# Conditional mixing and quantised feed-forward: two tiles mixed at once on 32x32 squares, with loads, row products and scales rearranged

## The diff under test

From tile 2 on tiles are mixed in pairs. The even tile of a pair uses the four squares on the diagonal of the array, as before; the odd tile uses four other squares: input rows of quarter m+1 and output rows of quarter m. For that the odd tile's x is loaded once more, moved by 32 rows (`x_turned`), its attention columns are placed accordingly (`places`, in place of an identity and a zeroed `attT`), and its bias is copied into `turned_bias`; its straight copy is loaded at the end and used by the residual. Loads of the mixing weights, b2 and the identities are issued by ScalarE; the gate and up weights are loaded earlier. VectorE splits the mixing weights before `attT` is copied, takes one part of the splitting of the down weights, and GpSimd the other, between its first row products. GpSimd forms the row products of a tile in two instructions with the product of the intermediate between them. VectorE's two scale instructions are put between the others of a step.

```diff
+    PAIRED = 2
+    PAIRS = (T - PAIRED) // 2
-        attT = sb("attT", [STACK, G, QUAD], BF16)
+        attT = sb("attT", [STACK, P], BF16)
+        turned_bias = sb("turned_bias", [P, PAIRS])
+        x_turned = sb("x_turned", [P, PAIRS, H])
+        def second(c):
+            return c >= PAIRED and c % 2 == 1
         def bias_of(c):
-            return blocks[:, C, c:c + 1]
+            n = (c - PAIRED) // 2
+            return turned_bias[:, n:n + 1] if second(c) else blocks[:, C, c:c + 1]
+        def quarter(m):
+            return slice(m * C, (m + 1) * C)
 # SyncE
             def load_x(t):
+                if second(t):
+                    n = (t - PAIRED) // 2
+                    sp.dma_start(x_turned[C:, n, :], x_tiles[t][:P - C]).then_inc(x_turned_in[n], 16)
+                    sp.dma_start(x_turned[:C, n, :], x_tiles[t][P - C:]).then_inc(x_turned_in[n], 16)
+                else:
+                    load_x_straight(t)
             sp.dma_start(cond[:], cond_pack).then_inc(cond_in, 16)
-            sp.dma_start(mix[:], mix_stack).then_inc(mix_in, 16)
-            sp.dma_start(b2_sb[:], b2).then_inc(b2_in, 16)
-            sp.dma_start(eyes[:], ident).then_inc(eye_in, 16)
             sp.dma_start(wd[:, 0], w_down.rearrange("(c p) n -> p c n", p=P)).then_inc(wd_in, 16)
             sp.dma_start(row_sb[:, 0:H], rows[:, 0:H]).then_inc(swd_in, 16)
+            load_wgu(0)
             load_x(0)
-            load_wgu(0)
+            load_wgu(1)
             sp.dma_start(row_sb[:, H:3 * H], rows[:, H:3 * H]).then_inc(inv_in, 16)
             load_x(1)
-            load_wgu(1)
             load_x(2)
             load_x(3)
             sp.dma_start(row_sb[:, 3 * H:], rows[:, 3 * H:]).then_inc(glu_rows_in, 16)
             for t in range(4, T):
                 load_x(t)
+            for t in range(PAIRED + 1, T, 2):
+                load_x_straight(t)
 # GpSimd
             pool.wait_ge(swd_in, 16)
+            pool.wait_ge(mix_step, 4)
             for i in range(IC):
                 nc.gpsimd.tensor_tensor(wd[:, 0, i, :], wd[:, 0, i, :], swd, ALU.mult).then_inc(wd_scaled, 1)
-            pool.wait_ge(wd_scaled, 1)
-            split_wd(nc.gpsimd, 1, 0).then_inc(wd_split_pool, 1)
-            pool.wait_ge(wd_split_dve, 1)
-            split_wd(nc.gpsimd, 2, 1).then_inc(wd_split_pool, 1)
+            def split_wd_again(i):
+                pool.wait_ge(wd_split_dve, i + 1)
+                split_wd(nc.gpsimd, 2, i).then_inc(wd_split_pool, 1)
+            def weigh_half(c, half):
+                return nc.gpsimd.tensor_tensor(xs[:, c % XS_BUFS, half], y[:, c % Y_BUFS, :], inv_gu[:, half], ALU.mult)
...
-                        nc.gpsimd.tensor_tensor(xs[:, c % XS_BUFS], y[:, c % Y_BUFS, :].unsqueeze(1).broadcast_to((P, 2, H)),
-                                                inv_gu, ALU.mult).then_inc(xs_done, 1)
-                    if c == 2:
-                        split_wgu()
+                    weigh_half(c, 0).then_inc(xs_gate_done, 1)
                 if has(s, "xi"):
                     smooth_inter(s - LAG["xi"])
+                if has(s, "xs"):
+                    weigh_half(s - LAG["xs"], 1).then_inc(xs_done, 1)
+                if s in (1, 2):
+                    split_wd_again(s - 1)
+                if s == 2:
+                    split_wgu()
 # ScalarE
+            act.dma_start(mix[:], mix_stack).then_inc(mix_in, 16)
+            act.dma_start(b2_sb[:], b2).then_inc(b2_in, 16)
+            act.dma_start(eyes[:], ident).then_inc(eye_in, 16)
...
-            sum_low_halves(0)
+            for n in range(WGU_LOADS):
+                sum_low_halves(n)
             act.wait_ge(blocks_done, 3)
...
             evict_y(1)
-            sum_low_halves(1)
             act.wait_ge(flag_mm, 1)
             nc.scalar.copy(split_flag[:].bitcast(F32), flag_ps).then_inc(flag_done, 1)
+            evict_y(2)
             rscales_ready(act, 0)
             quantise(0, 0, qg_done)
             quantise(0, 1, qu_done)
-            evict_y(2)
             evict_y(3)
 # VectorE
             split_mix(once, 0)
+            split_mix(once, 1)
...
-            split_mix(once, 1)
             dve.wait_ge(mix_step, 1)
             split_mix(twice, 0)
...
-            dve.wait_ge(attT_mm, 1)
-            dve.wait_ge(attT_zeroed, 1)
-            nc.vector.tensor_copy(attT[:, :, 0:T], attT_ps.rearrange("p (t s) -> p s t", s=G)).then_inc(attT_done, 1)
             dve.wait_ge(mix_step, 2)
             split_mix(twice, 1)
+            dve.wait_ge(attT_mm, 1)
+            nc.vector.tensor_copy(attT[:], attT_ps).then_inc(attT_done, 1)
...
+            for m in range(G):
+                nc.vector.tensor_copy(turned_bias[quarter(m), :],
+                                      blocks[quarter((m + 1) % G), C, PAIRED + 1:T:2]).then_inc(bias_turned, 1)
-            dve.wait_ge(wd_scaled, 2)
-            split_wd(nc.vector, 1, 1).then_inc(wd_split_dve, 1)
+            dve.wait_ge(wd_scaled, IC)
+            for i in range(IC):
+                split_wd(nc.vector, 1, i).then_inc(wd_split_dve, 1)
...
-            dve.wait_ge(wd_split_pool, 1)
-            split_wd(nc.vector, 2, 0).then_inc(wd_split_dve, 1)
...
-                scale_slot(s - LAG["scale"])
                 if has(s, "up"):
                     up(s - LAG["up"])
+                scale_up(s - LAG["scale"])
                 if has(s, "inter"):
                     wait_tile(dve, up_done, s - LAG["inter"])
                     clip(s - LAG["inter"])
+                invert(s - LAG["scale"])
                 if has(s, "res"):
                     add_x(s - LAG["res"])
 # TensorE
+            def mix_pair(c):
+                n = (c - PAIRED) // 2
+                pe.wait_ge(x_in[c], 16)
+                pe.wait_ge(x_turned_in[n], 2 * 16)
+                wait_tile(pe, y_done, c - 1)
+                for m in range(G):
+                    nc.tensor.matmul(mix_ps[0][quarter(m), :], blocks[quarter(m), 0:C, c], x_sb[quarter(m), c, :],
+                                     start=True, stop=True)
+                    next_m = quarter((m + 1) % G)
+                    last = nc.tensor.matmul(mix_ps[1][quarter(m), :], blocks[next_m, 0:C, c + 1], x_turned[next_m, n, :],
+                                            start=True, stop=True)
+                last.then_inc(mix_done, 2)
...
                     if s == AHEAD + 1:
-                        mix_tile(s)
+                        mix_pair(s)
...
-                    if has(s, "mix") and s > AHEAD:
-                        mix_tile(s - LAG["mix"])
+                    if has(s, "mix") and s > AHEAD + 1 and s % 2:
+                        mix_pair(s - LAG["mix"])
...
             mix_tile(0)
             mix_tile(1)
-            mix_tile(2)
...
-            mix_tile(AHEAD)
+            mix_pair(PAIRED)
```

More of the change, by code:

```diff
@@ L86, in adaln_ffn_kernel @@
         mix = sb("mix", [STACK, MIX_WIDTH])
-        eyes = sb("eyes", [P, 2 * P], U16)
+        eyes = sb("eyes", [P, ident.shape[1]], U16)
         eye16 = eyes[:, 0:P].bitcast(FP16)
-        eye_bf = eyes[0:B, P:P + B].bitcast(BF16)
+        places = eyes[0:B, P:2 * P].bitcast(BF16)
         wgu = sb("wgu", [P, PARTS, HC, 2 * I])
@@ L153, in adaln_ffn_kernel @@
         logit_ps = bank[0:B, 2, 0:K]
-        attT_ps = bank[0:STACK, 1, 128:128 + B // 2].bitcast(BF16)
+        attT_ps = bank[0:STACK, 1, 128:128 + P]
         flag_ps = bank[0:1, 7, 0:1]
@@ L178, in adaln_ffn_kernel @@
         blocks_done = sem("blocks_done")
-        attT_zeroed = sem("attT_zeroed")
+        bias_turned = sem("bias_turned")
+        x_turned_in = [sem(f"x_turned_in_{n}") for n in range(PAIRS)]
         first_mixed = sem("first_mixed")
         first_y = sem("first_y")
-        second_xs = sem("second_xs")
         second_amax = sem("second_amax")
@@ L200, in adaln_ffn_kernel @@
         xs_done = sem("xs_done")
+        xs_gate_done = sem("xs_gate_done")
         xs_up_done = sem("xs_up_done")
@@ L284, in load_x, with load_x_straight @@
             def load_x(t):
+                if second(t):
[4 more added lines that the diff above has]
+                    load_x_straight(t)
+            def load_x_straight(t):
                 sp.dma_start(x_sb[:, t, :], x_tiles[t]).then_inc(x_in[t], 16)
@@ L322, in _ @@
             nc.gpsimd.memset(amax[:], 1.0).then_inc(amax_set, 1)
-            nc.gpsimd.memset(attT[:], 0.0).then_inc(attT_zeroed, 1)
             pool.wait_ge(wd_in, 16)
             pool.wait_ge(swd_in, 16)
+            pool.wait_ge(mix_step, 4)
             for i in range(IC):
                 nc.gpsimd.tensor_tensor(wd[:, 0, i, :], wd[:, 0, i, :], swd, ALU.mult).then_inc(wd_scaled, 1)
-            pool.wait_ge(wd_scaled, 1)
-            split_wd(nc.gpsimd, 1, 0).then_inc(wd_split_pool, 1)
-            pool.wait_ge(wd_split_dve, 1)
-            split_wd(nc.gpsimd, 2, 1).then_inc(wd_split_pool, 1)
             pool.wait_ge(inv_in, 16)
+            def split_wd_again(i):
```

(57 more changed lines are left out.)

## The computation

```python
h = gelu(embedding @ W0 + b0); h = gelu(h @ W1 + b1)          # 64 samples
att = softmax(h @ W2 + b2)                                    # 64 x 8
agg_w = einsum('bk,koi->boi', att, weight)                    # a 32x32 matrix per sample
y = einsum('boi,bih->boh', agg_w, x) + (att @ bias_k)[..., None]   # x: 64 x 32 x 512
y = y.reshape(2048, 512).astype(bfloat16)
qg, sg = quant(y * inv_gate); qu, su = quant(y * inv_up)      # by row: amax / 127, round
inter = silu((qg @ w_gate.T) * sg * s_wgate) * ((qu @ w_up.T) * su * s_wup)   # 256 wide
qi, si = quant(clip(inter, -10, 10).astype(bfloat16) * inv_inter)
out = x + (qi @ w_down.T) * si * s_wdown                      # 2048 x 512
```

## Where the time went without the edit

| | |
|---|---|
| time, median of 3 runs | 94.15 us (94.05 to 94.67) |
| the profiled execution | 93.7 us, span 91.9 us |
| PE busy | 76.6 us (83%) |
| DVE busy | 75.4 us (82%) |
| ACT busy | 68.8 us (75%) |
| POOL busy | 59.2 us (64%) |
| chain that ended last, by engine | PE 46%, DVE 22%, POOL 9%, issue 9%, DMA 5%, ACT 3% |
| DMA | 11.92 MB, HBM read 7.59 MB, written 4.19 MB |

### Its profile

One profiled execution on the slowest core, in us unless ns is written; L12 is line 12 of the kernel. 1 busy time (PEld: TensorE's weight loads), 2 busy tenths in 40 slices (PEclk: granted clock), 3 DMA queues, 4 the chain that ended last, 5 costly groups with the idle time before them and its releaser, 6 DMA issues.

```text
span 91.9 us, 1733 instructions
## 1 busy us (share of the span) xinstructions
PE 76.6 (83%) x549; PEld 37.5 (41%) x556; DVE 75.4 (82%) x163; ACT 68.8 (75%) x127; POOL 59.2 (64%) x59
## 2 busy tenths in 40 slices
PE   3998589779785899999999999999969779897830
PEld 1432131143223363636546363644636446442310
DVE  2068979889698879999998999999899999798840
ACT  6187333895998998998999899899978898833300
POOL 2002975859999997987979798797979353420000
PEclk9999999999999999999999999999999999999998
DMA  1999999999000003032030303113030320300372
GB/s 34 259 334 350 366 408 398 387 386 359 30 0 0 0 4 118 7 114 87 27 114 0 114 4 121 76 38 114 0 114 0 121 93 21 114 4 0 118 279 74
DMA packets 6490, 11.92 MB, mean 130 GB/s; under 512 B 752, under 2 KB 1264, under 8 KB 6480
## 3 DMA queue, kind: packets, MB, share of 16 engines
q1 hardware_dynamic: 6480, 11.79, 36.0%
HBM read 7.59 MB, written 4.19 MB: 128 GB/s over the span
## 4 chain that ended last, share of the span: by engine, by line
PE 46%; DVE 22%; POOL 9%; issue 9%; DMA 5%; ACT 3%; POOLq 1%; SPq 0%; DVEq 0%
PE bank L710 14%; PE bank L753 13%; PE bank L771 9%; DMA mix<-mix_stack 5%; PE bank L724 4%; POOL xs L373 4%; DVE amax L613 4%; DVE mix L532 3%; DVE amax L504 3%; POOL xs L371 2%; PE bank L734 2%; DVE bank L509 2%; DVE glu L499 2%; PE bank L804 2%; DVE res L521 2%
## 5 line engine op out<-in xcount | busy, mean ns | idle before, releaser
L373 POOL TENSOR_TENSOR xs<-y,row_sb 128x1024 f32<-128x1024 bf16 x14 | 30.5, 2182 | 1.0 <-ACT y L407 1.0
L753 PE MATMUL bank<-wd,qiT 128*128 128x512 bf16 x83 | 21.5, 388 | 3.1 <-ACT qiT L436 2.1
L410 ACT ACTIVATE xs<-xs,rscales 128x512 f32<-128x512 f32 x32 | 21.4, 722 | 1.6 <-DVE rscales L495 1.6
L710 PE MATMUL bank<-x_sb,blocks 32*32 32x512 f32 (+1 forms) x136 | 19.0, 650 | 0.4 <-DVE blocks L563 0.4
L771 PE MATMUL bank<-wgu,qT 128*128 128x256 bf16 x128 | 17.1, 275 | 1.9 <-ACT qT L453 1.1
L613 DVE TENSOR_REDUCE amax<-xs 128x2 f32<-128x1024 f32 x14 | 16.9, 1208 | 0.0
L349 POOL TENSOR_TENSOR glu<-glu,row_sb 128x256 f32<-128x256 f32 x15 | 10.9, 727 | 7.6 <-ACT glu L431 7.6
L771 PEld LDWEIGHTS bank<-wgu,qT 128*128 128x128 bf16 x128 | 12.0, 96 | 8.8 <-ACT qT L453 2.9
L753 PEld LDWEIGHTS bank<-wd,qiT 128*128 128x128 bf16 x90 | 7.6, 96 | 18.0 <-ACT qiT L436 10.3
L453 ACT ACTIVATE qT<-bank 128x1024 bf16<-128x1024 f16 x14 | 14.2, 1015 | 0.0
L354 POOL TENSOR_TENSOR xi<-inter,row_sb 128x256 f32<-128x256 bf16 x15 | 10.1, 676 | 4.3 <-DVE inter L514 4.3
(11 more groups left out here) (70 smaller groups left out, 73.5 us busy)
## 6 DMA issues: line engine op xcount, KB each, us to landing
x_sb<-x SPq DMA_DIRECT2D x16, 256.0 KB, 9.4
out<-res SPq DMA_DIRECT2D x15, 256.0 KB, 2.0
wgu<-w_gate_up SPq DMA_DIRECT2D x2, 512.0 KB, 7.2
wd<-w_down SPq DMA_DIRECT2D x1, 512.0 KB, 5.1
row_sb<-rows SPq DMA_DIRECT2D x1, 512.0 KB, 7.2
mix<-mix_stack SPq DMA_DIRECT2D x1, 396.0 KB, 4.2
row_sb<-rows SPq DMA_DIRECT2D x1, 384.0 KB, 8.9
row_sb<-rows SPq DMA_DIRECT2D x1, 256.0 KB, 5.2
```

The lines of the kernel that those rows point to most:

```text
L373: nc.gpsimd.tensor_tensor(xs[:, c % XS_BUFS], y[:, c % Y_BUFS, :].unsqueeze(1).broadcast_to((P, 2, H)), inv_gu, ALU.mult).then_inc(xs_done, 1)
L410: nc.scalar.activation(xs[:, c % XS_BUFS, half, :], xs[:, c % XS_BUFS, half, :], ACT.Copy, bias=ROUND_MAGIC, scale=gu_scale(rscales, c, ha ...
L710: last = nc.tensor.matmul(mixed[quarter, :], blocks[quarter, 0:C, c], x_sb[quarter, c, cut], start=True, stop=True)
L753: last = nc.tensor.matmul(down_bank(c), qiT[:, c % 2, i, :], top_half(wd[:, n, i]), start=(n == 0 and i == 0), stop=(n == PARTS - 1 and i ...
```

## Measured

Change in run time: +6.5%.

The kernel became slower: 100.55 us against 94.31 us for the kernel before beside it, a ratio of 1.065 (95% interval 1.0598 to 1.0703). The profiled execution took 100.69 us with a span of 97.6 us.

A forecast was written before the change was run, and what follows sets the result against it. TensorE was taken to set the middle's pace, VectorE once mixing ends. 94.15 - 3.1 (nine middle tiles) - 0.2 (VectorE-bound tiles behind) + 0.2 (start) = 91.1 us, range 89.3 to 93.6.

The forecast's parts named there:

- with the two small scale instructions moved between others it no longer stands still for their results, and I take it to about 3.65: Middle of the kernel, VectorE: no more standing for the scale instructions' results, its pace going from 3.82 to about 3.65 us.
- a pair of tiles costs little more than one tile does now, so about 0.45 us per tile goes: Mixing on TensorE mid-kernel: second four squares run beside the first, 0.45 us less per tile, from 4.04 to about 3.6.
- The forecast of 3.7 us a tile: Middle of the kernel: TensorE, VectorE and GpSimd at about 3.6 with some waits; 4.04 to 3.7 saves 3.1 us.
- The start, taken as nearly even: Start of the kernel: earlier splitting of the mixing weights against added GpSimd work and an earlier load; 0.2 us worse.
- The strongest way to the other side in the prediction: Mixing: squares sharing rows take turns, pace stays 4.04, start loses about 1.2 us: 95.4 us; over 1% slower, 0.08.

## Afterwards

### Why the prediction was wrong

The prediction said 91.1 us (89.3 to 93.6), faster; measured were 100.55 us, 6.2 us more than before.

The main cause is the place of VectorE's two scale instructions, and the step that failed is the sentence "with the two small scale instructions moved between others it no longer stands still for their results, and I take it to about 3.65". It looked at what VectorE does between two instructions and not at who waits for their result. The scales of tile c+2 release ScalarE's quantising and with it all of TensorE's transposes, gate and up products of that tile. The change put them behind VectorE's up product of tile c, which waits for GpSimd's glu product (the silu of the gate times a row of scales). That closed a ring over all four engines: glu of c, up, scale, reciprocal, quantise, transpose, gate and up product of c+2, silu, glu of c+2. It takes 8.46 us for two tiles in the changed kernel, where the kernel before took 8.07. With the two scale instructions alone put back the kernel took 95.76 us, 1.0251 of before in place of 1.065; the late scales alone in the old kernel took 97.25 us, 1.0393. That is (1.065 - 1.0251) x 94.31 = 3.8 us by undoing it and 0.0393 x 93.48 = 3.7 us by doing it alone, of the 6.2.

More than half of that is lost between the row maxima of tile 2 and tile 4: 10.34 us in the changed kernel, 8.08 with the scales put back; 7.18 in the kernel before, 9.34 there with late scales alone. In the changed kernel GpSimd reached its first glu product at 26.32 us, and VectorE stood 2.20 us for it with the row maximum of tile 2 over since 24.92. TensorE stood behind, and its granted clock was 0.60 between 30 and 34 us; with the scales put back it was 1.00 there. The runs do not part what the waits cost from what the slower clock behind them cost.

The second step that failed is the gain itself, "a pair of tiles costs little more than one tile does now, so about 0.45 us per tile goes". Its first half is right: a pair took 1.05 us, one tile 1.02. But the mean per tile is not what TensorE's steps see. One step of two carries the whole 1.05 us and the next carries none. With the scales and the start put back (the start is the order of the loads and the places of the splits of the weights), the first took 4.28 us and VectorE waited in it for TensorE; the second took 3.83, in which VectorE had no waits, and its own pace of 3.82 had been in the trace of the kernel before. Their sum, 8.11 us, is that of the kernel before, 8.07. TensorE did not use the time that is free in the second step: it stood 0.98 us there before its down product, until ScalarE had evicted the quantised intermediate, where the kernel before has its mixing. With half of the mixing left out the first step took 3.91 us and the second 3.82; the whole kernel still took 94.45 us, 1.0144 of before, so this reading is borne out by the steps and not by the total. The halves of the row products were not the reason: with them undone too, the steps stayed at 4.29 and 3.83.

The forecast of 3.7 us a tile also counted three engines and left out ScalarE. In the kernel before, ScalarE was busy 30.00 of the 32 us from 34 to 66, at 4.04 us a tile; that is about 3.8 us of work a tile, an estimate from these two numbers. With half of the mixing left out it was busy 31.66 of the same 32 us. By this estimate 3.7 was less than ScalarE's own work, and the prediction gave no reason why that should shrink.

The start, taken as nearly even, was 1.2 us late at the first mixing: the conditioning data reached TensorE at 5.50 us and not at 3.10, with the mixing weights issued beside them by ScalarE.

```profile
3.10 0.50 PEld L673 LDWEIGHTS bank<-cond 128*128 128x128 f32 x2 [0.63 <-DMA cond<-cond_pack]
...
5.50 0.50 PEld L716 LDWEIGHTS bank<-cond 128*128 128x128 f32 x2 [3.03 <-DMA cond<-cond_pack]
```

(The first row is from the kernel before, the second from the changed one.) But little of the delay was left further on: with the scales put back, the row maximum of tile 2 started at 23.40 us with the new start and at 23.35 with the old one. The start undone alone changed nothing (1.0655), and undone beside the scales nothing clear of the intervals (1.016 against 1.0251). That the remainders of the down weights, added between GpSimd's first row products, did harm is not shown: with late scales alone the old kernel lost 2.2 us between tile 2 and tile 4 without them.

The strongest way to the other side in the prediction, squares in the same rows taking turns, did not happen; the time went up for another reason.

What the prediction had no term for is time outside the recorded span: 1.8 us in every execution of the kernel before, 2.5 to 3.2 us in every kernel with the pairs, 1.8 again with the late scales alone. That is about 1.2 of the 6.2 us. The 14 added transfers alone, behind all other loads, leave it at 1.8 and the time at 1.0002 of before. What brings it was not found.

So of 6.2 us: the scales 3.7 to 3.8 (shown by undoing and by doing alone), about 1.2 outside the span (seen, cause open), and about 1.2 inside it that the runs do not part; pairs with all the rest undone are still 1.0207 of before. The part inside is lost before tile 4: with scales and start put back its row maximum started at 31.12 us and not at 29.96, and from there to tile 15 it was 44.10 us against 44.74. One candidate is the copying of the bias of the odd tiles, which VectorE does ahead of its first row products and maxima. In the run with the pairs alone these four copies lie in the chain that ended last, from 12.21 to 13.40 us. No run tests them.

### What to carry to other kernels

Before moving a small instruction into a gap of its engine, ask who waits for its result and what the instructions now ahead of it wait for; a result that releases the next tile belongs ahead of any wait on the present one. Work halved by doing two tiles at once helps only where every step gets its half, or the engine can run ahead; compare the longest step and not the mean, and see whether the work that goes had filled a wait. When forecasting a new pace, count the work per tile of every engine, ScalarE here too. And where the chain of waits blames an engine that itself idles in each step (GpSimd had 40% of it, with 0.4 to 0.8 us of waiting in front of each glu product in the middle), follow one tile around the engines first: putting back two instructions on VectorE brought the time from 1.065 to 1.0251 of before with GpSimd's work as it was.

### What the runs showed of the hardware that was not expected

- Eight 32x32 squares, two in each set of rows, with 512 fp32 columns each, took 1.05 us up to the next product, four took 1.02.
- Four copies of 32x7 on VectorE took 0.93 us together in the changed kernel, and 1.19 to 2.58 us in the four runs with the start put back; the longest ran from 11.05 us on beside GpSimd's scaling and splitting of the down weights. Whether GpSimd's work is the reason was not tested.
- Time minus span is the same from run to run for one kernel before (1.76 to 1.84 us), but 2.5 to 3.2 us for the kernels with pairs.
